# x Hadamard-transformed beside the output projection, transformed mean row added; up weights made ternary inside the first up pass; down by output quarters

### What does this kernel compute?

```python
x = layernorm(x + attn(x))     # queries only at tokens with i % 10 == 0, keys i..i+9 ...
x = layernorm(x + ffn(x))
# a token that is no query has all scores 0: softmax is uniform over all 8192 rows,
# so its attention output is one row for all of them (the mean row)
def hbitlinear(x, w):
    xq = act_quant(fwht(x))    # Hadamard over the last axis, then 8 bits by the token's largest
    wq = weight_quant(w)       # ternary, by the mean of |w| over the whole matrix
    return einsum('bsd,fd->bsf', xq, wq)
h = relu(hbitlinear(x, w_up)) ** 2        # 2048 -> 4096
ffn = hbitlinear(h, w_down)               # 4096 -> 2048
```

### What was edited?

- x is also handed over transposed and, per core, with its query tokens first (so that they lie in tile 0); it is split into two bfloat16 parts and its Hadamard matmuls are put between the output projection's. The last two levels (butterflies) follow on VectorE.
- The attention rows get a Hadamard transform of their own. Tile 0 takes its rows from it; tiles 1 to 7 take its mean row, spread over the partitions by a matmul. Selection matmuls and per-tile transposes are gone, and the mean of a token is removed by zeroing its first transformed column.
- The rows of x are added up by GpSimd in place of VectorE, 128 x 2,048 at a time.
- The up weights are loaded, made ternary and used at once in the first up pass, and parked for the other three. Up results are handled in pairs of 512 columns.
- The down weights are no longer parked: their sum is made during the second and third up passes, and they are loaded again and made ternary during the down stage, by quarters of the output columns over all eight token tiles. The quantised hidden tiles, x and the result stay in SBUF; x and the attention rows are read anew and added there by GpSimd.

```diff
+            def own(cc):
+                if cc >= 2:
+                    sp.wait_ge(v_z.sem, v_z["ol", cc - 2])
+                else:
+                    sp.wait_ge(p_at.sem, p_at["w", 47])
+                d_own[cc % 2].dma(sp.dma_start(out=ost[cc % 2][:, :],
+                                               in_=xo_d[cc]), cc)
...
+            def up_load(j):
+                if j == 4:
+                    sp.wait_ge(v_z.sem, v_z["q", 3])
+                    sp.wait_ge(g_z.sem, g_z["add", NT - 1])
+                if j == 5:
+                    sp.wait_ge(p_z.sem, p_z["xq", NT - 1, 1])
+                d_wq[slot_up(j)].dma(sp.dma_start(
+                    out=wst[slot_up(j)][:, :], in_=wup_d[j]), j)
+
+            up_load(4)
+            up_load(5)
+            for j in range(32):
+                sp.wait_ge(a_w.sem, a_w["sgn", 0, j])
+                d_wp[j % 4].dma(sp.dma_start(out=wup_park[j],
+                                             in_=upsb[j % 4][:, :]), j)
+                if j + 6 < 32:
+                    up_load(j + 6)
+
...
+            def dn_load(i):
+                if i == 2:
+                    sp.wait_ge(a_f.sem, a_f["qa", 5])
+                else:
+                    sp.wait_ge(a_w.sem, a_w["sgn", 1, i - 3])
+                d_wd[i % 3].dma(sp.dma_start(out=wds[i % 3][:, :],
+                                             in_=wdn_d[i]), ("q", i))
...
+            def x_load(j):
+                out = acc if j == 0 else xsl[(j - 1) % 3]
+                d_x[j and 1 + (j - 1) % 3].dma(gp.dma_start(
+                    out=out[:, :], in_=x_full[j * 128:(j + 1) * 128, :]), j)
+
+            for j in range(4):
+                x_load(j)
+            for j in range(1, NX):
+                if j == 1:
+                    gp.wait_ge(d_x[0].sem, d_x[0][0])
+                else:
+                    gp.wait_ge(g_x.sem, g_x["x", j - 1])
+                i = (j - 1) % 3
+                gp.wait_ge(d_x[1 + i].sem, d_x[1 + i][j])
+                g_x.up(gp.tensor_tensor(acc[:, :], acc[:, :], xsl[i][:, :],
+                                        AX.add), ("x", j))
+                if j + 3 < NX:
+                    gp.wait_ge(g_x.sem, g_x["x", j])
...
+                if t == 4:
+                    gp.wait_ge(v_z.sem, v_z["out", NT - 1])
+                    gp.wait_ge(a_z.sem, a_z["hm", 3])
+                g_z.up(gp.tensor_tensor(hx[t][:, :], hx[t][:, :], hm[:, :],
+                                        AX.add), ("add", t))
+            gp.wait_ge(d_bl.sem, d_bl["all"])
+            gp.wait_ge(d_mb.sem, d_mb["all"])
+            for t in range(NT):
+                gp.wait_ge(d_yl[t].sem, d_yl[t][t])
+                g_y.up(gp.tensor_tensor(ys[t][:, :], ys[t][:, :],
+                                        (meanb if t else bandl)[:, :],
+                                        AX.add), ("add", t))
...
+            def had_x(g, t):
+                b = (g * 8 + t) % 4
+                claim(b)
+                if t == 0:
+                    te.wait_ge(v_z.sem, v_z["ol", 4 * g + 3])
+                for j in range(4):
+                    for ts in range(2):
+                        src = (oh if ts == 0 else ol)[(4 * g + j) % 8]
+                        mm = te.matmul(
+                            pb[b][:, :], src[:, t * 128:(t + 1) * 128],
+                            hh4[:, j * 512:(j + 1) * 512],
+                            start=(j + ts == 0), stop=(j + ts == 4))
+                p_z.up(mm, ("hx", g, t))
+                seen_by[b] = (v_z if t % 2 else a_z, ("hx", g, t))
+
             for h in range(NH):
...
+                if h == 4:
+                    te.wait_ge(d_hh.sem, d_hh["all"])
+                if h >= 4:
+                    for t in (2 * (h % 4), 2 * (h % 4) + 1):
+                        had_x(h // 4 - 1, t)
+            for t in range(NT):
+                had_x(3, t)
...
+            for k in range(4):
+                claim(k)
+                for j in range(4):
+                    cc = 4 * k + j
+                    mm = te.transpose(pb[k][:, j * 128:(j + 1) * 128],
+                                      band[:, cc * 128:(cc + 1) * 128],
+                                      ident[:, :])
+                p.up(mm, ("bt", k))
+                seen_by[k] = (v_z, ("bl", k))
...
+            def up_pair(m):
+                q = m // 16
+                b = m % 3
                 claim(b)
-            def up_proj(n):
-                q = n // NFCH
-                b = n % 3
-                claim(b)
-                te.wait_ge(d_up[n % 4].sem, d_up[n % 4][n])
-                for cc in range(NCH):
-                    mm = te.matmul(
-                        pb[b][:, 0:256], ups[n % 4][:, cc * 128:(cc + 1) * 128],
-                        xq[:, cc * T + q * 256:cc * T + (q + 1) * 256],
-                        start=(cc == 0), stop=(cc == NCH - 1))
-                p.up(mm, ("up", n))
-                seen_by[b] = (a_f, ("r", n))
+                if m == 0:
+                    te.wait_ge(a_z.sem, a_z["xq", 1, 1])
+                elif m % 16 == 0:
+                    te.wait_ge(a_z.sem, a_z["xq", 2 * q + 1, 1])
+                for i in range(2):
+                    n = 2 * m + i
+                    if m < 16:
+                        te.wait_ge(a_w.sem, a_w["sgn", 0, n])
+                    else:
+                        te.wait_ge(d_up[n % 4].sem, d_up[n % 4][n])
+                    for cc in range(NCH):
+                        mm = te.matmul(
+                            pb[b][:, i * 256:(i + 1) * 256],
+                            ups[n % 4][:, cc * 128:(cc + 1) * 128],
+                            xq[:, cc * T + q * 256:cc * T + (q + 1) * 256],
+                            start=(cc == 0), stop=(cc == NCH - 1))
+                p.up(mm, ("up", m))
+                seen_by[b] = (a_f, ("r", m))
...
+            def down(q, t, k, last):
+                i = 8 * q + k
+                te.wait_ge(a_w.sem, a_w["sgn", 1, i])
+                for j in range(4):
+                    fc = 4 * k + j
+                    mm = te.matmul(
+                        pb[t][:, :], hq[t][:, fc * 128:(fc + 1) * 128],
+                        w8d[i % 16][:, j * 512:(j + 1) * 512],
+                        start=(fc == 0), stop=(fc == NFCH - 1))
...
-            def add_rows(lo, hi):
-                v = v_x
-                for j in range(lo, hi):
-                    half = acc[:, j % 2 * 1024:j % 2 * 1024 + 1024]
-                    ve.wait_ge(d_x[j % NXS].sem, d_x[j % NXS][j])
-                    ve.wait_ge(v.sem, v.n - 1 if j else v.n)
-                    v.up(ve.tensor_tensor(half, half, xsl[j % NXS][:, :],
-                                          AX.add), ("x", j))
-
-            add_rows(0, 32)
...
+            def outer(t):
+                ve.wait_ge(a_z.sem, a_z["hx", 3, NT - 2])
+                ve.wait_ge(v.sem, v.n)
+                for i, op in ((0, AX.add), (1, AX.subtract)):
+                    v.up(ve.tensor_tensor(
+                        apx(btmp, i * 512, [[1024, 2], [1, 512]]),
+                        apx(hx[t], 0, [[1024, 2], [1, 512]]),
+                        apx(hx[t], 512, [[1024, 2], [1, 512]]), op))
+                ve.wait_ge(v.sem, v.n)
+                for i, op in ((0, AX.add), (1, AX.subtract)):
+                    v.up(ve.tensor_tensor(
+                        hx[t][:, i * 1024:(i + 1) * 1024], btmp[:, 0:1024],
+                        btmp[:, 1024:2048], op))
+                ve.wait_ge(v.sem, v.n)
+                v.up(ve.memset(hx[t][:, 0:1], 0.0), ("out", t))
...
+            def shift(t):
+                ve.wait_ge(v.sem, v.n)
+                if t < 4:
+                    if t:
+                        ve.wait_ge(a_z.sem, a_z["hm", 3])
+                    v.up(ve.tensor_tensor(hx[t][:, :], hx[t][:, :],
+                                          (hm if t else fb)[:, :], AX.add),
+                         ("add", t))
+                    ve.wait_ge(v.sem, v.n)
+                else:
+                    ve.wait_ge(g_z.sem, g_z["add", t])
+                v.up(ve.tensor_reduce(zmax[:, t:t + 1], hx[t][:, :], AXL.X,
+                                      AX.max, apply_absolute_value=True))
...
             def wsign(m, j):
-                s = (32 if m == 0 else 96) + j
                 se.wait_ge(v_w.sem, v_w["rnd", m, j])
-                if j >= 2:
-                    se.wait_ge(d_wp[j % 2].sem,
-                               d_wp[j % 2]["dn" if m else "up", j - 2])
-                elif m == 1:
-                    se.wait_ge(d_wp[j % 2].sem, d_wp[j % 2]["up", 30 + j])
-                a_w.up(se.activation(w8[j % 2][:, :], wst[s % 3][:, :],
-                                     ACT.Sign, bias=negr[:, :],
-                                     saturate=False),
+                if m == 0:
+                    out, src = ups[j % 4], wst[slot_up(j)]
+                    if j >= 4:
```

(248 more changed lines are left out.)

1054 lines of the change are left out of this document (417 added, 637 removed).

### What did one profiled run look like?

One profiled execution on the slowest core, in us unless ns is written; L12 is line 12 of the kernel. 1 busy time (PEld: TensorE's weight loads), 2 busy tenths in 40 slices (PEclk: granted clock), 3 DMA queues, 4 the chain that ended last, 5 costly groups with the idle time before them and its releaser, 6 DMA issues.

```text
span 1738.3 us, 20214 instructions; the slowest of 8 cores (1711.3 to 1738.3 us)
## 1 busy us (share of the span) xinstructions
PE 1221.0 (70%) x6665; PEld 823.3 (47%) x6665; DVE 723.1 (42%) x1222; ACT 572.4 (33%) x804; POOL 172.2 (10%) x325
## 2 busy tenths in 40 slices
PE   2737778988877467344332279996785877899996
PEld 0216778888767123122111157664553555444442
DVE  2234325535100001555564423676667567831212
ACT  0003310212332431344344367754453543120101
POOL 1111111211000000000011111101110110000000
PEclk9978775555588778777666699998987988999998
DMA  9997987969799995455435499974865766633231
GB/s 271 334 302 248 314 270 221 301 184 313 232 337 344 327 347 194 148 208 201 145 145 192 172 299 334 316 249 157 267 224 192 252 214 201 227 127 116 97 121 48
DMA packets 85589, 399.52 MB, mean 230 GB/s; under 512 B 10279, under 2 KB 10535, under 8 KB 53519
## 3 DMA queue, kind: packets, MB, share of 16 engines
q0 software_dynamic: 42128, 218.65, 37.8%
q1 hardware_dynamic: 43359, 179.59, 31.1%
HBM read 356.78 MB, written 41.94 MB: 229 GB/s over the span
## 4 chain that ended last, share of the span: by engine, by line
PE 40%; DMA 28%; DVE 15%; issue 11%; ACT 4%; DVEq 1%; POOL 0%; ACTq 0%; SPq 0%; POOLq 0%
PE pb L824 13%; DMA mem<-x_full 7%; PE pb L751 5%; DMA mem<-wo 4%; PE pb L556 4%; DMA mem<-wup_park 4%; PE pb L591 4%; DMA mem<-wv 3%; DMA mem<-wup 3%; DMA mem<-wk_t 3%; DVE mem L990 3%; PE pb L766 3%; PE pb L633 2%; DMA mem<-xw 2%; PE pb L648 2%
## 5 line engine op out<-in xcount | busy, mean ns | idle before, releaser
L751 PE MATMUL pb<-mem 128*128 128x256 bf16 x2048 | 250.3, 281 | 28.5 <-issue 15.9
L851 DVE TENSOR_TENSOR mem<-mem 128x1024 f32<-128x1024 f32 x128 | 154.7, 1223 | 215.0 <-DMA mem<-x_full 214.2
L751 PEld LDWEIGHTS pb<-mem 128*128 128x128 fp8e4 x2048 | 205.5, 101 | 75.5 <-issue 40.0
L824 PE MATMUL pb<-mem 128*128 128x512 fp8e4 x1024 | 226.6, 385 | 9.3 <-ACT mem L1434 5.7
L1325 ACT ACTIVATE mem<-mem 128x2048 fp8e4<-128x2048 f32 x64 | 127.3, 2001 | 267.4 <-DVE mem L990 257.5
L766 PE MATMUL pb<-mem 128*128 128x512 bf16 x512 | 139.8, 422 | 79.3 <-DVE mem L1119 79.3
L701 PE MATMUL pb<-mem 128*128 128x512 bf16 x256 | 68.4, 434 | 167.8 <-DVE mem L1010 167.8
L824 PEld LDWEIGHTS pb<-mem 128*128 128x128 bf16 x1024 | 101.2, 99 | 134.0 <-issue 16.9
L1312 ACT ACTIVATE mem<-mem 128x2048 f32<-128x2048 f32 x64 | 121.9, 1905 | 118.4 <-DMA mem<-wup 109.6
L1113 DVE TENSOR_TENSOR mem<-mem 128x256 f32<-128x256 f32 x128 | 54.1, 422 | 181.2 <-ACT mem L1413 180.6
L701 PEld LDWEIGHTS pb<-mem 128*128 128x128 bf16 x256 | 27.4, 109 | 210.8 <-issue 189.2
(11 more groups left out here) (140 smaller groups left out, 1299.8 us busy)
## 6 DMA issues: line engine op xcount, KB each, us to landing
mem<-x_full POOLq DMA_DIRECT2D x128, 512.0 KB, 11.9
mem<-wup POOLq DMA_DIRECT2D x64, 1024.0 KB, 11.0
mem<-wdn POOLq DMA_DIRECT2D x64, 1024.0 KB, 8.2
mem<-wup_park SPq DMA_DIRECT2D x128, 256.0 KB, 6.1
mem<-wq SPq DMA_DIRECT2D x16, 1024.0 KB, 11.6
mem<-wk_t SPq DMA_DIRECT2D x16, 1024.0 KB, 12.1
mem<-wv SPq DMA_DIRECT2D x16, 1024.0 KB, 14.1
mem<-wo SPq DMA_DIRECT2D x16, 1024.0 KB, 13.7
```

Of the source, the lines that this page charges most:

```text
L751: mm = te.matmul(pb[b][:, 0:256], ups[n % 4][:, cc * 128:(cc + 1) * 128], xq[:, cc * T + q * 256:cc * T + (q + 1) * 256], start=(cc == 0), ...
L824: mm = te.matmul(pb[b0 + ns][:, :], hql[t % 2][:, fc * 128:(fc + 1) * 128], dns[fc][:, ns * 512:(ns + 1) * 512], start=(fc == 0), stop=(fc ...
L851: v.up(ve.tensor_tensor(half, half, xsl[j % NXS][:, :], AX.add), ("x", j))
```

### What were the times without the change?

| what | us |
|---|---|
| three runs | 1,749.59, 1,756.85 (median), 1,789.79 |
| profiled execution: span of its slowest core | 1,738.3 |
| sum of x done, mean row's matmuls (chain of waits) | about 447 |
| last output-projection matmul (chain) | about 680 |
| first up matmul (chain) | about 1,002 |
| first down matmul (chain) | 1,487 |
| last down matmul (chain) | 1,723 |
| output-projection matmuls, busy (line 648) | 69.0 |
| TensorE busy over the span | 1,221.0 |
| DMA bytes moved | 399.5 MB |

### What was expected?

The prediction saw no full resource in the input stage, but a serial chain per tile across three engines with four weight roundings in it. Terms +35, -177, -50 and +20 gave about -172 us: 1,585 us, between 1,525 and 1,690.

### Faster or slower?

New time over old: 0.9438, so faster.

The changed kernel takes 1,658.2 us (median of 4 runs, 1,648.2 to 1,660.7) against 1,753.2 us for the kernel before on the same chip: ratio 0.9438, 95% interval 0.9395 to 0.9481, so 5.6% faster. The time lies within the range that was given, but the gain is 95 us where 172 were summed up. The profiled execution spans 1,657.6 us on its slowest core (1,738.3 before).

The account below looks back on a forecast made before the run.

Parts of the forecast that it names:

- the range that was given: Whole kernel: predicted time between 1,525 and 1,690 us, with 1,585 us as the point forecast.
- the forecast of -172 us: Whole kernel: sum of +35 (output projection), -177 (input stage), -50 (later up passes) and +20 us (down stage).
- The input stage in 145 us in place of 322.: Last output-projection matmul to first up matmul: 145 us left of 322, a term of -177 us.
- The terms of what is left: Input stage: about 28 us mean row, 30 us butterflies, eight quantisations at 8 to 10 us, 15 us weight scale.
- the move of the Hadamard matmuls: Hadamard matmuls go from the input stage under the output projection, which grows by perhaps 35 us.
- The output projection grows by 35 us.: Output projection: its 69 us of TensorE work receive 256 more 512-column matmuls, for perhaps 35 us more.
- The rounding costs the first pass little, since it waits for 36 MB anyway.: First up pass: still waits for some 36 MB of loads and stores, so rounding up weights there costs little.
- Pairs of 512 columns shorten the later passes by 50 us.: Later up passes: shortened by some 50 us, towards the 390 us of up and Hadamard matmuls.
- The down stage 20 us longer.: Down stage: keeps 1,024 matmuls but must begin while its weights are still being made, 20 us more.
- The way to the slow side, GpSimd's additions.: Row sum on GpSimd: at 12 us per row with load, sum ends near 756 us, kernel at about 1,890 us.

### Why the direction held and half of the gain was missing

The main cause of the measured gain is that the rounding of the up weights (loading them again, making them ternary and storing them) left the input stage. Between the last output-projection matmul and the first up matmul, every tile of 128 tokens stood in one chain with the load, rounding, sign and store of four weight tiles. Taken out of the kernel before by itself, that work shortened the stage from 321 to 210 us and the kernel by 6.1% (ratio 0.939); the whole change came to 5.6%.

The changed kernel still has to do this work, in its first up pass. Leaving it out there as well brought the changed kernel from ratio 0.944 to 0.919. So the rounding cost 6.1% where it was and costs 2.5% where it is: of the gain of 5.6%, 3.6% is its move, and 2.0% (0.939 to 0.919) is all the rest together.

Point by point, against the forecast of -172 us (times from the profiles):

- **The input stage in 145 us in place of 322.** It took 159 (740 to 899 us). The terms of what is left were nearly right; the quantisations took 84 us and not 64 to 80, and 8.4 us of them are two VectorE operations held up beside GpSimd (last section). But the forecast did not split the gain, and named the move of the Hadamard matmuls first. With the rounding alone taken out of the kernel before, the stage took 210 us. Moving the Hadamard matmuls, with all else that was changed in the stage, made the other 51 us, and the output projection grew by 60 for it: nothing net as the loads were ordered.
- **The output projection grows by 35 us.** It grew by 60. The forecast took the 256 added matmuls, 65 us of TensorE, for about half hidden. TensorE was idle in 49 of the stretch's 173 us instead, most of it waiting for x: with the loads of x in ScalarE's own queue the stretch ended 26 us earlier and the kernel gained 1.0%. With the Hadamard matmuls all behind the projection, and the last six loads of x behind its weights, the kernel took the same time (ratio 0.947, intervals overlapping).
- **The rounding costs the first pass little, since it waits for 36 MB anyway.** This step failed: it costs 44 us. Without the rounding the pass took 80 us, not 116, and began 10 us earlier. The forecast took the pass's 36 MB for given, but most of them are the rounding's own loads and stores: with ready tiles the pass moved 8 MB. Nor was it what the pass waited for before: there it moved 28 MB in 90 us, and at that rate (316 GB/s) 36 MB take an estimated 113 us, near the 116 that were measured. The forecast's own figure held the 26 us that it left out.
- **Pairs of 512 columns shorten the later passes by 50 us.** They shortened by 25, and two errors that ran against each other stand behind that figure. The first: with the queue of the second error set right, passes 2 to 4 take 88, 93 and 89 us, 113 less than the 383 of before. How much of this the pairs made is not shown; VectorE's 41 us of rounding the down weights left these passes in the same change. The second: passes 2 and 3 lost 83 us to SyncE's queue, which waited 207 us for ScalarE's sums of the down weights with the next up tiles behind that wait; with the 32 loads for these sums issued by GpSimd the kernel took 1,566.5 us, ratio 0.898. The forecast looked at the bytes and the engines of these passes and not at the order of waits within the queue that issues their loads; in the kernel before, the same loads had been GpSimd's.
- **The down stage 20 us longer.** It became 22 us longer. The trace shows TensorE waiting 26 us for ScalarE's signs at its start, in seven waits of up to 11.5 us; no run tries this by itself.
- **The way to the slow side, GpSimd's additions.** It did not come about. One addition takes 4.51 us, 1.8 times what VectorE took for two half rows, and the sum was ready at 396 us, before the attention windows ended at 443 us (447 before).

Together: +60 -164 +26 -25 +22, which is -81 us between the spans of the two profiled executions. The medians differ by 95 us, since the kernel before was faster in its profiled execution than in any of its timed runs. What the queues of the sums (4.6%) and of x (1.0%) and the rounding in pass 1 (2.5%) would give together was not measured.

### What carries over to other kernels?

Before a stage is rebuilt, find which work stands in its chain only because of where it was put; here moving the weights' rounding made 3.6 of the 5.6% gained, while moving the Hadamard matmuls gave nothing net as their loads were ordered. When loads are moved from one issuing engine to another, read that queue as a program of its own: every wait in it holds back all loads behind it, whatever slots are free. A queue that waits long on one engine while the DMA engines are half idle is the sign to look for.

### What did the runs show of the hardware?

A VectorE operation on a single column took about as long as a whole GpSimd addition (4.5 us). While GpSimd added four tiles (800 to 822 us) in the changed kernel, the timeline of VectorE and GpSimd shows (start, us, engine, line and operation):

```profile
800.44 21.97 POOL L522 TENSOR_TENSOR mem<-mem 128x2048 f32<-128x2048 f32 x4 [17.54 <-DVE mem L1086]
...
813.34 0.16 DVE L1016 RECIPROCAL mem<-mem 128x1 f32<-128x1 f32 x1 [1.74 <-ACT mem L1502]
813.61 4.37 DVE L1018 TENSOR_TENSOR mem<-mem 128x1 f32<-128x1 f32 x1
818.08 4.35 DVE L1020 TENSOR_TENSOR mem<-mem 128x1 f32<-128x1 f32 x1
822.53 0.15 DVE L1022 TENSOR_SCALAR mem<-mem 128x1 f32<-128x1 f32 x1
...
823.90 0.16 DVE L1006 TENSOR_TENSOR mem<-mem 128x1 f32<-128x1 f32 x1
```

After GpSimd's last addition (822.4 us) a one-column operation with two inputs takes 0.16 us again; the operations with one tensor input were not held up beside GpSimd (the reciprocal took 0.16 us, a reduction of 2,048 columns 2.29). The two that were held cost 8.4 us of the input stage. The Trainium skill's page "SBUF — State Buffer", section "SBUF: two separate sides", states that a VectorE operation with two inputs in SBUF and a GpSimd operation that reads SBUF exclude each other for the whole instruction; the trace agrees, with 4.37 us in place of 0.16.

The Trainium skill's "DMA: Bandwidth & Descriptors", section "Issuing engines are not separate DMA queues", states that issuing from several engines saves only the issuing time, which is usually small. Here the issuing engine's time held waits for compute as well, and the measurement decides: 80 us from moving 32 loads to another issuer.

The Trainium skill's "GPSIMD Engine Reference", section 3.1, gives 4,497 ns for an addition of 2,048 float32 columns; the trace agrees, with 4,511 ns over 63 of them.
